# The seam between routing and experts in a one-core attention and mixture-of-experts kernel: table arithmetic moved, two token tiles transposed by TensorE

## The chip, the cores and the metric

One core of a Trainium2 chip runs the whole program. The metric is the device time of one execution in microseconds (us). The kernel before was run three times, and one more execution was profiled.

## The reference

```python
x = x + attention(layernorm(x), ctx)            # 8 x 256 tokens of 512, 32 heads, 8 groups
h = layernorm(x)                                # 2048 tokens of 512
logits = h @ gate_w.T                           # 32 experts
w = softmax(logits)[top 4 by score], normalised to sum 1
large = sum over the 4 experts of  w * (silu(h @ Wg[e]) * (h @ Wu[e])) @ Wd[e]           # 192 wide
small = the same with expert e // 2 of a second set, 128 wide
x = x + large + 0.05 * small
```

All in float32. Each token goes to four of 32 experts, so there are 8192 (token, expert) pairs.

## The kernel before

The program is three blocks, one after the other. All engines leave a block before any enters the next.

**Attention** is untouched by the change, apart from its start being of use below: TensorE begins with 20 transposes of the identity (L903) while the first inputs arrive, and then projects (L687).

**Routing** (`route`) gives every (token, expert) pair a place. The pairs of one expert fill slots of 128 rows; an expert has at least one slot, and there are at most 96 (`NS`). VectorE finds the top four of 16 tiles of 128 tokens, counts, and works out each pair's place: row within the slot (`rf`, negated) and slot number (`qf`). Then a table row by slot is built by TensorE (L1303): for each of the 16 tiles and each of the 4 choices one matmul of a 128 x 128 matrix `rown` (token number where the row matches) with a 128 x 96 matrix `ohq` (1 where the slot matches), all 64 summed in `tab_ps`. Tile t's matmuls wait for its `rown` and its `ohq`. VectorE makes `ohq` for all 16 tiles (L1420). `rown` comes in two ways: for the first `COMPARED` = 10 tiles ScalarE makes it alone, with four Abs and one Relu (`rows`, L1167 and L1170); for the other six VectorE compares (`ohr`, L1415) and ScalarE scales by the token number (`numbers`, L1151). Before `ohr`, VectorE computes small tables (L1405 to L1412): `cum_i`, `more` and `turns` (loop counts), and `slot_e` and `slot_buf` (each slot's expert and weight buffer). After the table's last matmul it copies `tab_ps` to `tabf` (L1424) and derives from it, in four more instructions, the token numbers `tok` for the gathers and the destination rows `dst` for the adds (L1426 to L1429). Here `done(...)` means that VectorE waits for that instruction's own end before it goes on.

**Experts** (`experts`) runs the slots, 78 in these inputs. For slot s, with buffers alternating by parity:

- GpSimd gathers 128 rows of 544 numbers (the token's x and its 32 expert weights) from `xd` to `xg` with an indirect DMA (L1517); token numbers come from `tok`.
- x has to be turned to lie with its 512 features on the partitions. For slot 0 TensorE does it: four transposes (L1663) into `xt_ps`, and one copy by ScalarE (L1578) to `xT`. For all others VectorE transposes 32 x 32 blocks (`turn`, L1619), ScalarE's queue issues four DMAs that move the blocks (`x_move`, L1557, `stage<-xb`), and VectorE copies into `xT` (`place`, L1626).
- TensorE multiplies `xT` by the gate weights (`g_ps`) and the up weights (`u_ps`): `gate_up`, L1678, eight instructions each. ScalarE applies silu (L1562), VectorE multiplies silu, up and weight (`gated`, L1631 and L1633), TensorE transposes the product (L1687), VectorE copies it (`at_evac`, L1597), TensorE multiplies by the down weights (`down`, L1695), ScalarE copies the result (`y_evac`, L1568) and GpSimd adds it to the rows of `out` with an indirect DMA (L1531).

Order on TensorE for slot s: transposes of slot s - 1's product, `gate_up(s)`, `down(s - 1)`. On ScalarE: silu(s), `x_move(s + 3)`, `y_evac(s - 1)`. On VectorE: weight of s + 1, `place(s + 1)`, `turn(s + 3)`, `gated(s)`, `at_evac(s)`. Ahead of the slots TensorE does 16 transposes of the identity (`keep_clock(16)`, L1669), whose results nobody reads, then the four of slot 0's x. GpSimd gathers slots 0 and 1 at once, slot 2 once the x of slot 0 is transposed, slot 3 once `turn(1)` is done, and so on. Weights of an expert (2 MB) lie in one of four buffers; SyncE's queue loads the next ones (L990) each time TensorE is through with an expert.

Of the kernel before, what the change touches and what calls it, by code (L numbers as in the profile page):

```python
# [14 lines left out]
P = 128  # L15
# [958 lines left out]
NW = 4  # L974
# [3 lines left out]
COMPARED = 10  # L978
# [14 lines left out]
def route(nc, gw, gw_loaded, xs, ident, new, xd, out, tabs, wts, W, w_loaded, kept, xd_stored):  # L993
# [4 lines left out]
    tok, dst, slot_e, slot_buf, cum_i, turns = tabs  # L998
    with ExitStack() as ctx:
# [27 lines left out]
        none = sb("none", [P, 1], F32)  # L1027
# [21 lines left out]
        tabf, empty, far = sb("tabf", [P, NS], F32), sb("empty", [P, NS], F32), sb("far", [P, NS], F32)  # L1049
# [258 lines left out]
        def _(dve):  # L1308
# [113 lines left out]

            dve.wait_ge(tab_full, 1)
            done(dve.tensor_copy(tabf[:, :], tab_ps[:, 0:NS]))  # L1424

            done(dve.tensor_scalar(empty[:, :], tabf[:, :], 0.0, none[:, :], ALU.is_equal, ALU.mult))  # L1426
            dve.tensor_scalar(tok[:, 0:NS], tabf[:, :], 1.0, 1.0, ALU.max, ALU.subtract)
            done(dve.tensor_tensor(far[:, :], tabf[:, :], empty[:, :], ALU.add))
            done(dve.tensor_scalar(dst[:, :], far[:, :], 1.0, None, ALU.subtract))  # L1429


def experts(nc, ident, xd, out, tabs, wts, W, w_loaded):
# [3 lines left out]
    tok, dst, slot_e, slot_buf, cum_i, turns = tabs  # L1436
    with ExitStack() as ctx:
# [3 lines left out]

        idx = [sb(f"gidx{i}", [P, 1], U32) for i in range(2)]
# [12 lines left out]
        xt_ps = ps("xt_ps", [P, 512])  # L1455
# [6 lines left out]
        xt_full, x0_ready, turned, copied, gu_full = (sem(n) for n in ("xt_full2", "x0_ready", "turned", "copied",  # L1462
                                                                       "gu_full"))
        x_ready = [sem(f"x_ready{i}") for i in range(2)]
        wn_ready, wt_ready = sem("wn_ready"), sem("wt_ready")
        sg_ready, a_ready, at_full, at_empty = sem("sg_ready"), sem("a_ready"), sem("at_full"), sem("at_empty")
# [5 lines left out]
        def moved(s, p):  # L1472

            return (s - p) * (QB * DMA // 2) + p * QB * DMA
# [25 lines left out]
        @block.gpsimd  # L1500
        def _(pool):
            def gather(s, p):

                if isinstance(s, int) and s == 2:
                    pool.wait_ge(xt_full, 1)
                elif not (isinstance(s, int) and s < 2):
                    pool.wait_ge(turned, s - 2)
                if not (isinstance(s, int) and s < 2):
                    pool.wait_ge(wn_ready, s - 1)
                if isinstance(s, int) and s < 4:  # L1510
                    rows = tok[:, s:s + 1]
# [8 lines left out]
            def add(s, p):  # L1520


                pool.tensor_copy(yidx[p][:, :], dst[:, bass.ds(s, 1)]).then_inc(yi_ready, 1)
# [24 lines left out]

        @block.scalar
        def _(act):  # L1550
            def x_move(s, p):

                act.wait_ge(turned, s)
                if not (isinstance(s, int) and s < 3):
                    act.wait_ge(copied, s - 2)
                for i in range(QB):
                    act.dma_start(stage[p][:, i, :, :].rearrange("m c r -> m (c r)"),  # L1557
                                  xb[p][i * Q:(i + 1) * Q, :]).then_inc(x_ready[p], DMA)

            def silu(s, p):  # L1560
                act.wait_ge(gu_full, s + 1)
                act.activation(sg[p][:, :], g_ps[p][:, 0:IW], ACT.Silu).then_inc(sg_ready, 1)  # L1562

            def y_evac(s, p):
                act.wait_ge(slots_done, s + 1)
                if not (isinstance(s, int) and s < 2):
                    act.wait_ge(y_added, (s - 1) * DMA)
                act.copy(yb[p][:, :], y_ps[:, :]).then_inc(y_empty, 1)  # L1568

            def slot(s, p, first=False):  # L1570
                silu(s, p)
                x_move(s + 3, 1 - p)
                if not first:
                    y_evac(s - 1, 1 - p)

            act.activation(first[:, :], ident[:, 0:1], ACT.Silu).then_inc(passed, 1)
            act.wait_ge(xt_full, 1)
            act.copy(xT[0][:, :, :], xt_ps[:, :].rearrange("p (c t) -> p c t", c=C)).then_inc(x0_ready, 1)  # L1578
            x_move(1, 1)
            x_move(2, 0)  # L1580
            slot(0, 0, first=True)
            slot(1, 1)
            n, last = count(act)
            with act.Fori(1, NS // 2) as i:
                with act.If(i < n):
                    slot(i * 2, 0)
                    slot(i * 2 + 1, 1)
            y_evac(last + 1, 1)
            for p in range(2):
                act.wait_ge(x_ready[p], n * (QB * DMA) + QB * DMA)  # L1590
                act.sem_inc(passed, 1)

        @block.vector
        def _(dve):
# [19 lines left out]
            def turn(s, p):  # L1614

                weight_next(s, p)
                if not (isinstance(s, int) and s < 3):
                    dve.wait_ge(x_ready[p], moved(s - 2, p))
                dve.transpose(xb[p][:, :], xg[p][:, 0:D].rearrange("t (c q j) -> t j c q", c=C, j=QB)).then_inc(turned, 1)  # L1619

            def place(s, p):

                dve.wait_ge(x_ready[p], moved(s, p))
                if not (isinstance(s, int) and s < 2):
                    dve.wait_ge(gu_full, s - 1)
# [24 lines left out]
            slot(0, 0)  # L1650
            slot(1, 1)
# [7 lines left out]
        def _(pe):  # L1659
            def transpose_x0():  # L1660
                pe.wait_ge(x_loaded[0], DMA)
                for c in range(C):
                    m = pe.transpose(xt_ps[:, c * P:(c + 1) * P], xg[0][:, c * P:(c + 1) * P], ident[:, :])  # L1663
                m.then_inc(xt_full, 1)

            def keep_clock(n):

                for _ in range(n):
                    pe.transpose(xt_ps[:, 0:P], ident[:, :], ident[:, :])  # L1669

            def gate_up(s, p, buf):
                if isinstance(s, int) and s == 0:
                    pe.wait_ge(x0_ready, 1)
                else:
                    pe.wait_ge(copied, s)
                for ps_, g in ((g_ps, 0), (u_ps, 1)):
                    for c in range(C):
# [22 lines left out]
            def slot(s, p, first=False):  # L1700
                e = pe.value_load(slot_e[0:1, bass.ds(s, 1)], min_val=0, max_val=E_ - 1)
                buf = pe.value_load(slot_buf[0:1, bass.ds(s, 1)], min_val=0, max_val=NW - 1)
                if not first:
# [3 lines left out]
                if not first:  # L1707
# [16 lines left out]
def build(nc, t, out):  # L1724
    xd = nc.dram_tensor("xd", (NT * P, XW), F32, kind="Internal").ap()
    with ExitStack() as ctx:
# [7 lines left out]
                sb("slot_buf", [P, NS + 6], I32), sb("cum_i", [P, E_], I32), sb("turns", [P, 2], I32))  # L1734
# [49 lines left out]
```

## Time and profile before

| what | value |
|---|---|
| median of 3 runs | 1032.56 us (1029.6 to 1033.31) |
| the profiled execution's own time | 1028.99 us |
| its span in the trace | 1027.2 us |
| mean granted TensorE clock, share of 2.4 GHz | 0.977 |
| TensorE, VectorE, ScalarE, GpSimd busy, share of the span | 95%, 54%, 31%, 29% |
| last matmul of the routing table ends | 439.62 us from the span's start |
| first matmul of slot 0's `gate_up` | 447.77 us |

The span is what the trace covers; the profiled execution's own time is 1.8 us longer. The engine that works nearly all the time is TensorE. Its granted clock is a share of 2.4 GHz: 1.00 or 0.50.

### The profile page before, as it was taken

Reading aid. Unit: us, or ns where it says so; the run is one execution under the profiler, and the core shown is the slowest. Engines: PE = TensorE matmul, PEld = TensorE weight load, DVE = VectorE, ACT = ScalarE, POOL = GpSimd, SP = SyncE. Lnnn points to the kernel's source line nnn. Section 1 sums busy time; section 2 is a strip of 40 time slices with the busy share of each in tenths; the row PEclk is TensorE's granted clock in tenths of the full one; section 3 lists DMA queues with packets and bytes.
Section 4 is the critical chain, followed back from the end, with each engine's and each line's share of the span. In section 5 each row is a group of like instructions: output and inputs, shape, how many; then the busy total and the mean of one; then the engine's idle time right before and its main releaser. Section 6 shows DMA issues by size and latency. Waiting matters only on the chain.

```text
span 1027.2 us, 18902 instructions
## 1 busy us (share of the span) xinstructions
PE 973.1 (95%) x5188; PEld 624.8 (61%) x5189; DVE 551.2 (54%) x1382; ACT 313.3 (31%) x632; POOL 299.5 (29%) x397
## 2 busy tenths in 40 slices
PE   8789999999999898489999999999999999999995
PEld 6557676676666555356666666666666666666662
DVE  5677777777767736944443434444443444444341
ACT  2245455555545554921111111111111111111111
POOL 3011101010111001233444344343444434343433
PEclk9999999999999999669999999999999999999998
DMA  6163144241323017348887998989888899889654
GB/s 225 38 170 79 59 103 104 65 111 56 89 68 94 25 48 292 129 101 201 223 237 184 273 249 222 254 219 254 211 216 222 224 244 262 217 213 258 129 110 83
DMA packets 102683, 168.51 MB, mean 164 GB/s; under 512 B 15536, under 2 KB 65840, under 8 KB 98288
## 3 DMA queue, kind: packets, MB, share of 16 engines
q1 hardware_dynamic: 36624, 103.11, 31.6%
q0 software_dynamic: 17872, 43.58, 22.8%
q10 hardware_dynamic: 48144, 21.25, 7.6%
q8 instruction: 27, 0.44, 0.2%
q14 instruction: 16, 0.13, 0.0%
HBM read 101.56 MB, written 29.36 MB: 127 GB/s over the span
## 4 chain that ended last, share of the span: by engine, by line
PE 55%; DMA 1%; issue 0%; ACTq 0%; ACT 0%; POOL 0%; DVE 0%; POOLq 0%
PE y_ps L1695 19%; PE g_ps L1678 17%; PE u_ps L1678 16%; PE at_ps L1687 2%; DMA out_x<-yb,yidx 0%; DMA xg<-xd,tok 0%; ACTq L1557 0%; POOL out_x L1531 0%; PE xt_ps L1663 0%; ACT yb L1568 0%; ACT xT L1578 0%; ACT sg L1562 0%; DVE a L1631 0%; DVE a L1633 0%; POOLq L1539 0%
## 5 line engine op out<-in xcount | busy, mean ns | idle before, releaser
L1695 PE MATMUL y_ps<-W,aT 128*128 x468 | 213.7, 592 | 0.2 <-issue 0.2
L1531 POOL DMA_INDIRECT out_x<-yb,yidx x78 | 124.9, 1601 | 252.7 <-ACT yb L1568 129.5
L519 DVE TENSOR_REDUCE mx<-s 128x2 f32<-128x512 f32 x256 | 163.4, 682 | 59.2 <-PE s L710 58.5
L1678 PE MATMUL g_ps<-W,xT 128*128 x624 | 183.2, 437 | 0.9 <-ACT xT L1578 0.9
L398 ACT ACTIVATE pt<-stp 128x512 f32<-128x512 f32 x256 | 139.0, 596 | 142.0 <-PE stp L724 141.3
L1678 PE MATMUL u_ps<-W,xT 128*128 x624 | 181.4, 434 | 0.0
L1678 PEld LDWEIGHTS u_ps<-W,xT 128*128 128x128 f32 x624 | 119.1, 191 | 49.9 <-issue 0.8
L1695 PEld LDWEIGHTS y_ps<-W,aT 128*128 128x128 f32 x468 | 88.8, 190 | 87.2 <-issue 75.1
L1678 PEld LDWEIGHTS g_ps<-W,xT 128*128 128x128 f32 x624 | 113.5, 192 | 39.0 <-issue 2.4
L1562 ACT ACTIVATE sg<-g_ps 128x320 f32<-128x320 f32 x78 | 34.1, 438 | 291.1 <-PE u_ps L1678 291.1
L1597 DVE COPY aT<-at_ps 128x384 f32<-128x384 f32 x78 | 43.5, 558 | 137.3 <-PE at_ps L1687 137.3
L1568 ACT COPY yb<-y_ps 128x512 f32<-128x512 f32 x78 | 45.7, 586 | 199.5 <-DMA out_x<-yb,yidx 126.4
L1631 DVE SCALAR_TENSOR_TENSOR a<-u_ps,wt,sg 128x192 f32<-128x192 f32 x78 | 32.6, 417 | 131.2 <-ACT sg L1562 131.2
L1517 POOL DMA_INDIRECT xg<-xd,gidx x79 | 79.6, 1007 | 64.8 <-POOL gidx L1513 63.0
L710 PE MATMUL s<-kst,qst 96*128 96x256 bf16 x512 | 81.5, 274 | 11.6 <-DVE mx L519 10.8
L1619 DVE STREAM_TRANSPOSE xb<-xg 128x512 f32<-128x512 f32 x80 | 87.4, 1092 | 0.0
L724 PE MATMUL stp<-qst,kst 98*128 98x256 bf16 x512 | 77.2, 272 | 1.9 <-DMA qst<-nm 1.6
L710 PEld LDWEIGHTS s<-kst,qst 96*128 96x128 bf16 x512 | 43.6, 97 | 52.6 <-DVE mx L519 26.1
L740 PE MATMUL ov<-pt,vx 128*32 128x256 f32 x1024 | 68.5, 385 | 2.1 <-ACT xo L382 2.0
L724 PEld LDWEIGHTS stp<-qst,kst 98*128 98x128 bf16 x512 | 48.8, 97 | 14.8 <-issue 4.6
L1687 PEld LDWEIGHTS at_ps<-ident,a 128*128 128x128 f32 x234 | 30.2, 141 | 43.9 <-issue 42.1
L679 PE MATMUL side<-xnT,Wq 128*128 128x256 f32 x224 | 55.5, 389 | 0.0
(210 smaller groups left out, 898.1 us busy)
## 6 DMA issues: line engine op xcount, KB each, us to landing
W<-in_wts SPq DMA_DIRECT2D x32, 1280.0 KB, 7.9
W<-in_wts SPq DMA_DIRECT2D x32, 768.0 KB, 5.7
stage<-xb ACTq DMA_DIRECT2D x320, 64.0 KB
qst<-q SPq DMA_DIRECT2D x42, 256.0 KB, 5.0
xs<-in_x SPq DMA_DIRECT2D x8, 512.0 KB, 3.7
ctxT<-in_ctx SPq DMA_DIRECT2D x8, 512.0 KB, 4.1
out_x<-xs SPq DMA_DIRECT2D x16, 256.0 KB, 2.2
kst<-k SPq DMA_DIRECT2D x48, 64.0 KB, 2.3
```

What stands on the lines that cost most here:

```text
L398: act.activation(pt[g % 2][:, 2 * (j % 2) + r, :, :], stp[n % STP][:, :, :], ACT.Exp, scale=DH ** -0.5).then_inc(exp_done, 1)
L519: dve.tensor_reduce(mx[j // CH % 2][:, h:2 * G:G], s1[r][:, :, :], AX.X, ALU.max)\
L679: m = pe.matmul(side[:, k * S:(k + 1) * S], Wq[:, c, (2 * n + k) * P:(2 * n + k + 1) * P], xnT[:, c, :], start=(c == 0), stop=(c == C - 1))
L710: m = pe.matmul(s1[r][:, t, :], qst[b % 2][0:ROWS_QK, head(j, r), t * P:(t + 1) * P], kst[b % 2][0:ROWS_QK, head(j, r) // C, :], start=Tru ...
L724: m = pe.matmul(stp[n % STP][:, t, :], kst[b % 2][0:ROWS_ST, head(j, r) // C, t * P:(t + 1) * P], qst[b % 2][0:ROWS_ST, head(j, r), :], st ...
L740: m = pe.matmul(ov[c * VW:(c + 1) * VW, g % 2, :], vx[b % 2][:, t, g % 2 * C + c, :], pt[(b * G + g) % 2][:, c, t, :], start=(t == 0), sto ...
L1517: pool.indirect_dma_start(xg[p][:, :], None, xd[:, :], bass.IndirectOffsetOnAxis(rows, 0))\
L1531: pool.indirect_dma_start(out[:, :], bass.IndirectOffsetOnAxis(yidx[p][:, :], 0), yb[p][:, :], None, compute_op=ALU.add).then_inc(y_added, ...
L1619: dve.transpose(xb[p][:, :], xg[p][:, 0:D].rearrange("t (c q j) -> t j c q", c=C, j=QB)).then_inc(turned, 1)
L1678: m = pe.matmul(ps_[p][:, 0:IW], xT[p][:, c, :], W[:, bass.ds(buf, 1), (2 * c + g) * IW:(2 * c + g + 1) * IW] .rearrange("p a f -> p (a f) ...
L1687: m = pe.transpose(at_ps[:, c, :], a[p][:, c * P:(c + 1) * P], ident[:, :])
L1695: m = pe.matmul(y_ps[:, :], aT[p][:, c, :], W[:, bass.ds(buf, 1), GW + c * D:GW + (c + 1) * D].rearrange("p a d -> p (a d)"), start=(c == ...
```

## The change

- VectorE's small tables (`cum_i`, `more`, `turns`, `slot_e`, `slot_buf`) are computed after the 16 `ohq` instead of before the `ohr`, with three waits on itself in place of five.
- `COMPARED` is 9: the tenth tile's `rown` also comes from VectorE's comparison and ScalarE's scaling.
- `tok` is computed straight from `tab_ps`. `empty`, `far` and `dst` are computed in the experts block, after its start; the first add waits for `dst`. `tabf` and `none` are handed over.
- The x of slot 1 too is transposed by TensorE and copied by ScalarE, as slot 0's was; `xt_ps` has two buffers. Slot 1 has no `turn`, `x_move` or `place`. The gather of slot 3 waits for the transposes of slot 1.
- `keep_clock(24)` in place of 16, and the x of slots 0 and 1 is transposed before `gate_up(0)`.
- TensorE transposes slot 0's product between the gate and the up matmuls of slot 1, and no longer ahead of both.
- The first two slots are written out by hand on ScalarE and VectorE: ScalarE does both copies, silu(0), `x_move(2)`, silu(1), `x_move(3)`, `x_move(4)`, `y_evac(0)`. The loop over the other slots is as before.

```diff
-COMPARED = 10
+COMPARED = 9
...
             done(dve.tensor_copy(jf[:, :, :], ji[:, :, :]))
-            done(dve.tensor_copy(cum_i[:, :], cum[:, :]))
-            done(dve.tensor_scalar(more[:, :], cum_i[:, E_ - 1:E_], 1, None, ALU.add))
-            done(dve.tensor_scalar(turns[:, 0:1], more[:, :], 1, None, ALU.arith_shift_right))
-            dve.tensor_scalar(turns[:, 1:2], turns[:, 0:1], 2, 2, ALU.mult, ALU.subtract)
-            dve.wait_ge(ends_full, 1)
-            done(dve.tensor_scalar(sef[:, :], cnt_ps[:, E_:E_ + NS], float(E_ - 1), None, ALU.min))
-            done(dve.tensor_copy(slot_e[:, 0:NS], sef[:, :]))
-            dve.tensor_scalar(slot_buf[:, 0:NS], slot_e[:, 0:NS], NW - 1, None, ALU.bitwise_and)
-
             for t in range(COMPARED, NT):
...
+            dve.wait_ge(ends_full, 1)
+            dve.tensor_copy(cum_i[:, :], cum[:, :])
+            done(dve.tensor_scalar(sef[:, :], cnt_ps[:, E_:E_ + NS], float(E_ - 1), None, ALU.min))
+            dve.tensor_scalar(more[:, :], cum_i[:, E_ - 1:E_], 1, None, ALU.add)
+            done(dve.tensor_copy(slot_e[:, 0:NS], sef[:, :]))
+            dve.tensor_scalar(turns[:, 0:1], more[:, :], 1, None, ALU.arith_shift_right)
+            done(dve.tensor_scalar(slot_buf[:, 0:NS], slot_e[:, 0:NS], NW - 1, None, ALU.bitwise_and))
+            dve.tensor_scalar(turns[:, 1:2], turns[:, 0:1], 2, 2, ALU.mult, ALU.subtract)
+
             dve.wait_ge(tab_full, 1)
-            done(dve.tensor_copy(tabf[:, :], tab_ps[:, 0:NS]))
-
-            done(dve.tensor_scalar(empty[:, :], tabf[:, :], 0.0, none[:, :], ALU.is_equal, ALU.mult))
-            dve.tensor_scalar(tok[:, 0:NS], tabf[:, :], 1.0, 1.0, ALU.max, ALU.subtract)
-            done(dve.tensor_tensor(far[:, :], tabf[:, :], empty[:, :], ALU.add))
-            done(dve.tensor_scalar(dst[:, :], far[:, :], 1.0, None, ALU.subtract))
+            dve.tensor_scalar(tok[:, 0:NS], tab_ps[:, 0:NS], 1.0, 1.0, ALU.max, ALU.subtract)
+            dve.tensor_copy(tabf[:, :], tab_ps[:, 0:NS])
...
-                if isinstance(s, int) and s == 2:
-                    pool.wait_ge(xt_full, 1)
+                if isinstance(s, int) and 2 <= s < 4:
+                    pool.wait_ge(xt_full, s - 1)
                 elif not (isinstance(s, int) and s < 2):
-                    pool.wait_ge(turned, s - 2)
+                    pool.wait_ge(turned, s - 3)
...
-            act.wait_ge(xt_full, 1)
-            act.copy(xT[0][:, :, :], xt_ps[:, :].rearrange("p (c t) -> p c t", c=C)).then_inc(x0_ready, 1)
-            x_move(1, 1)
+            for p in range(2):
+                act.wait_ge(xt_full, p + 1)
+                act.copy(xT[p][:, :, :], xt_ps[p][:, :].rearrange("p (c t) -> p c t", c=C)).then_inc(x01_ready, 1)
+            silu(0, 0)
             x_move(2, 0)
-            slot(0, 0, first=True)
-            slot(1, 1)
+            silu(1, 1)
+            x_move(3, 1)
+            x_move(4, 0)
+            y_evac(0, 0)
...
+            dve.tensor_scalar(empty[:, :], tabf[:, :], 0.0, none[:, :], ALU.is_equal, ALU.mult).then_inc(empty_ready, 1)
             for p in range(2):
                 dve.memset(a[p][:, IW:IP], 0.0)
+            dve.wait_ge(empty_ready, 1)
+            dve.tensor_tensor(far[:, :], tabf[:, :], empty[:, :], ALU.add).then_inc(far_ready, 1)
+            dve.wait_ge(far_ready, 1)
+            dve.tensor_scalar(dst[:, :], far[:, :], 1.0, None, ALU.subtract).then_inc(dst_ready, 1)
             weight_next(0, 0)
             weight_now(0, 0)
-            turn(1, 1)
+            weight_next(1, 1)
             turn(2, 0)
+            gated(0, 0)
+            weight_now(1, 1)
+            turn(3, 1)
+            at_evac(0, 0)
+            weight_now(2, 0)
+            place(2, 0)
+            gated(1, 1)
+            turn(4, 0)
+            at_evac(1, 1)
...
-            slot(0, 0)
-            slot(1, 1)
...
                 for ps_, g in ((g_ps, 0), (u_ps, 1)):
+                    if g and isinstance(s, int) and s == 1:
+                        transpose_a(0, 0)
...
-                if not first:
+                if not (isinstance(s, int) and s < 2):
                     transpose_a(s - 1, 1 - p)
...
-            keep_clock(16)
-            transpose_x0()
-            slot(0, 0, first=True)
+            keep_clock(24)
+            for p in range(2):
+                transpose_x(p)
+            slot(0, 0)
             slot(1, 1)
```

## Rows read from the trace of the kernel before

**Rows 1.** The page: busy time of each engine, share of the span.
```profile
PE 973.1 (95%) x5188; PEld 624.8 (61%) x5189; DVE 551.2 (54%) x1382; ACT 313.3 (31%) x632; POOL 299.5 (29%) x397
```

**Rows 2.** Stretches: length, busy of PE, PEld, DVE, ACT, POOL, granted clock, DMA.
```profile
436.00:438.00 2.00, 2.00 (x20) 1.31 (x18) 2.00 (x6) 2.00 (x4) 0.00 (x0) 0.50 0.70 110
...
452.00:454.00 2.00, 2.00 (x5) 1.20 (x4) 0.43 (x1) 0.00 (x0) 1.18 (x2) 0.58 0.46 110
...
456.00:458.00 2.00, 1.51 (x7) 1.18 (x8) 1.32 (x6) 0.00 (x0) 0.98 (x1) 1.00 0.39 91
```

**Rows 3.** Chain that ended last, 441 to 470 us: start, length, what.
```profile
442.19 3.55 DMA xg<-xd,tok
...
445.79 1.13 PE xt_ps L1663 x4
...
446.94 0.59 ACT xT L1578
...
447.77 4.63 PE g_ps L1678 x8
...
455.29 0.45 ACT sg L1562
...
456.49 0.55 PE at_ps L1687 x3
...
461.39 2.58 PE y_ps L1695 x6
464.30 2.15 PE g_ps L1678 x8
```

**Rows 4.** Timeline, 426 to 441 us: start, length, engine, line, what.
```profile
426.24 0.18 DVE L1405 CAST cum_i<-cum 128x32 int32<-128x32 f32 x1
...
427.56 3.69 DVE L1415 TENSOR_TENSOR ohr<-iota_n,rf 128x512 f16<-128x512 f16 x6
...
431.42 7.58 DVE L1420 TENSOR_TENSOR ohq<-iota_q,qf 128x384 f16<-128x384 f16 x16
432.12 7.50 PE L1303 MATMUL tab_ps<-ohq,rown 128*128 128x96 f16 x64 [8.18 <-DVE ohq L1420]
...
433.28 1.26 ACT L1167 ACTIVATE away<-iota_r,rf 128x128 f16<-128x128 f16 x4
...
435.29 3.77 ACT L1151 ACTIVATE rown<-ohr,number 128x512 f16<-128x512 f16 x6
...
439.66 0.26 DVE L1424 COPY tabf<-tab_ps 128x96 f32<-128x96 f32 x1 [0.66 <-PE tab_ps L1303]
...
440.67 0.21 DVE L1429 TENSOR_SCALAR dst<-far 128x96 uint32<-128x96 f32 x1
```

**Rows 5.** Timeline, transposes of the identity at the start and at the seam.
```profile
1.59 4.53 PE L903 MATMUL turn<-ident 128*128 128x128 f32 x20 [1.59 <-POOL ident L276]
6.67 1.99 PE L687 MATMUL turn<-ctxT,Wk 128*128 128x256 f32 x8 [0.56 <-DMA Wk<-in_wk]
...
441.43 3.65 PE L1669 MATMUL xt_ps<-ident 128*128 128x128 f32 x16 [1.80 <-PEq L999]
```

**Rows 6.** Timeline, 447 to 458 us: how x comes to its place.
```profile
447.34 0.15 DVE L1603 COPY wn<-xg 128x1 f32 x1 [1.06 <-DMA xg<-xd,tok]
...
448.52 5.93 ACTq L1557 DMA_DIRECT2D stage<-xb  x8
...
450.75 0.15 DVE L1603 COPY wn<-xg 128x1 f32 x1 [2.26 <-DMA xg<-xd,tok]
450.82 1.08 DVE L1619 STREAM_TRANSPOSE xb<-xg 128x512 f32<-128x512 f32 x1
...
453.42 0.43 DVE L1626 COPY xT<-stage 128x512 f32<-128x512 f32 x1 [1.42 <-DMA stage<-xb]
...
455.38 2.53 ACTq L1557 DMA_DIRECT2D stage<-xb  x4
```

**Rows 7.** Waits of SyncE's queue, 400 us to the end: us, times, longest.
```profile
SPq L990 <- PE y_ps L1695: 450.6, 56, 28.6
```

More of the change, by code:

```diff
@@ L993, in route @@
 def route(nc, gw, gw_loaded, xs, ident, new, xd, out, tabs, wts, W, w_loaded, kept, xd_stored):
-    tok, dst, slot_e, slot_buf, cum_i, turns = tabs
+    tok, dst, slot_e, slot_buf, cum_i, turns, tabf, none = tabs
     with ExitStack() as ctx:
@@ L1026, in route @@
         ohr = sb("ohr", [P, NT - COMPARED, K_, P], F16)
-        none = sb("none", [P, 1], F32)
         number, minus = sb("number", [P, NT], F32), sb("minus", [P, NT], F32)
@@ L1048, in route @@
         more = sb("more", [P, 1], I32)
-        tabf, empty, far = sb("tabf", [P, NS], F32), sb("empty", [P, NS], F32), sb("far", [P, NS], F32)
         xt_ps = [ps(f"r_xt{i}", [P, 512]) for i in range(2)]
@@ L1440, in experts @@
         sem = lambda n: ctx.enter_context(nc.semaphore(n))
+        empty, far = sb("empty", [P, NS], F32), sb("far", [P, NS], F32)
         idx = [sb(f"gidx{i}", [P, 1], U32) for i in range(2)]
@@ L1453, in experts @@
         yb = [sb(f"yb{i}", [P, D], F32) for i in range(2)]
-        xt_ps = ps("xt_ps", [P, 512])
+        xt_ps = [ps(f"xt_ps{i}", [P, 512]) for i in range(2)]
         g_ps = [ps(f"g_ps{i}", [P, 512]) for i in range(2)]
@@ L1461, in experts @@
         idx_ready, x_loaded = sem("idx_ready"), [sem(f"xg_loaded{i}") for i in range(2)]
-        xt_full, x0_ready, turned, copied, gu_full = (sem(n) for n in ("xt_full2", "x0_ready", "turned", "copied",
+        xt_full, x01_ready, turned, copied, gu_full = (sem(n) for n in ("xt_full2", "x01_ready", "turned", "copied",
                                                                        "gu_full"))
@@ L1472, in moved @@
         def moved(s, p):
-            return (s - p) * (QB * DMA // 2) + p * QB * DMA
+            return (s - p) * (QB * DMA // 2)
         @block.sync
@@ L1520, in add @@
             def add(s, p):
+                if isinstance(s, int) and s == 0:
+                    pool.wait_ge(dst_ready, 1)
                 pool.tensor_copy(yidx[p][:, :], dst[:, bass.ds(s, 1)]).then_inc(yi_ready, 1)
@@ L1551, in x_move @@
             def x_move(s, p):
-                act.wait_ge(turned, s)
-                if not (isinstance(s, int) and s < 3):
-                    act.wait_ge(copied, s - 2)
+                act.wait_ge(turned, s - 1)
+                if not (isinstance(s, int) and s < 4):
+                    act.wait_ge(copied, s - 3)
                 for i in range(QB):
@@ L1568, in y_evac, with slot @@
                 act.copy(yb[p][:, :], y_ps[:, :]).then_inc(y_empty, 1)
-            def slot(s, p, first=False):
+            def slot(s, p):
                 silu(s, p)
                 x_move(s + 3, 1 - p)
-                if not first:
-                    y_evac(s - 1, 1 - p)
+                y_evac(s - 1, 1 - p)
             act.activation(first[:, :], ident[:, 0:1], ACT.Silu).then_inc(passed, 1)
-            act.wait_ge(xt_full, 1)
-            act.copy(xT[0][:, :, :], xt_ps[:, :].rearrange("p (c t) -> p c t", c=C)).then_inc(x0_ready, 1)
-            x_move(1, 1)
+            for p in range(2):
+                act.wait_ge(xt_full, p + 1)
+                act.copy(xT[p][:, :, :], xt_ps[p][:, :].rearrange("p (c t) -> p c t", c=C)).then_inc(x01_ready, 1)
+            silu(0, 0)
             x_move(2, 0)
-            slot(0, 0, first=True)
-            slot(1, 1)
+            silu(1, 1)
+            x_move(3, 1)
+            x_move(4, 0)
+            y_evac(0, 0)
             n, last = count(act)
@@ L1589, in _ @@
             for p in range(2):
-                act.wait_ge(x_ready[p], n * (QB * DMA) + QB * DMA)
+                act.wait_ge(x_ready[p], n * (QB * DMA) + (1 - p) * QB * DMA)
                 act.sem_inc(passed, 1)
@@ L1616, in turn @@
                 weight_next(s, p)
-                if not (isinstance(s, int) and s < 3):
+                if not (isinstance(s, int) and s < 4):
                     dve.wait_ge(x_ready[p], moved(s - 2, p))
@@ L1623, in place @@
                 dve.wait_ge(x_ready[p], moved(s, p))
-                if not (isinstance(s, int) and s < 2):
-                    dve.wait_ge(gu_full, s - 1)
+                dve.wait_ge(gu_full, s - 1)
                 dve.tensor_copy(xT[p][:, :, :].rearrange("m c (i r) -> m c i r", i=QB),
@@ L1659, in _, with transpose_x @@
         def _(pe):
-            def transpose_x0():
-                pe.wait_ge(x_loaded[0], DMA)
+            def transpose_x(p):
+                pe.wait_ge(x_loaded[p], DMA)
                 for c in range(C):
-                    m = pe.transpose(xt_ps[:, c * P:(c + 1) * P], xg[0][:, c * P:(c + 1) * P], ident[:, :])
+                    m = pe.transpose(xt_ps[p][:, c * P:(c + 1) * P], xg[p][:, c * P:(c + 1) * P], ident[:, :])
                 m.then_inc(xt_full, 1)
@@ L1668, in keep_clock @@
                 for _ in range(n):
-                    pe.transpose(xt_ps[:, 0:P], ident[:, :], ident[:, :])
+                    pe.transpose(xt_ps[1][:, 0:P], ident[:, :], ident[:, :])
             def gate_up(s, p, buf):
-                if isinstance(s, int) and s == 0:
-                    pe.wait_ge(x0_ready, 1)
+                if isinstance(s, int) and s < 2:
+                    pe.wait_ge(x01_ready, s + 1)
                 else:
-                    pe.wait_ge(copied, s)
+                    pe.wait_ge(copied, s - 1)
                 for ps_, g in ((g_ps, 0), (u_ps, 1)):
+                    if g and isinstance(s, int) and s == 1:
+                        transpose_a(0, 0)
                     for c in range(C):
@@ L1698, in down, with slot @@
                 m.then_inc(slots_done, 1)
-            def slot(s, p, first=False):
+            def slot(s, p):
                 e = pe.value_load(slot_e[0:1, bass.ds(s, 1)], min_val=0, max_val=E_ - 1)
                 buf = pe.value_load(slot_buf[0:1, bass.ds(s, 1)], min_val=0, max_val=NW - 1)
-                if not first:
+                if not (isinstance(s, int) and s < 2):
                     transpose_a(s - 1, 1 - p)
@@ L1706, in slot @@
                 gate_up(s, p, buf)
-                if not first:
+                if not (isinstance(s, int) and s == 0):
                     down(s - 1, 1 - p, pe.value_load(slot_buf[0:1, bass.ds(s - 1, 1)], min_val=0, max_val=NW - 1))
-            keep_clock(16)
-            transpose_x0()
-            slot(0, 0, first=True)
+            keep_clock(24)
+            for p in range(2):
+                transpose_x(p)
+            slot(0, 0)
             slot(1, 1)
```

6 lines of the change are left out of this document (4 added, 2 removed).

## The prediction

> **What bounds the kernel now.** I read the page first: TensorE is busy 95% of the span, no other engine over 54% [rows 1]. Then the granted clock by stretches, since TensorE's time depends on it: 0.50 during the table's matmuls, a mean of 0.58 from 452 to 454, 1.00 afterwards [rows 2]. At levels 0.50 and 1.00 a mean of 0.58 over 2 us puts the rise near 453.7. Then the chain that ended last through the seam [rows 3]: the gather of slot 0's x, its four transposes, ScalarE's copy, slot 0's gate and up matmuls from 447.77 to 455.26, silu and gating until 456.49, and from there TensorE without a gap. From 461.39 it repeats: down 2.58, transposes 464.30 - 461.39 - 2.58 = 0.33, gate 2.15, up as much again, 7.21 us a slot. So what is taken out ahead of slot 2's gate matmuls, which start at 464.30, leaves the total, and what is taken from VectorE or ScalarE later does not. Last, the timeline of the table stage, whose end frees the gather [rows 4].
>
> **Table.** VectorE's small tables take 427.56 - 426.24 = 1.32 us ahead of the `ohr` [rows 4]. They go, and a seventh `ohr` comes, 3.69 / 6 = 0.61. So the `ohq` start 0.71 earlier and end at 438.3. TensorE follows them: its 64 matmuls took 7.50 of their 7.58 us and ended at 439.62, now 438.9. ScalarE must not be later: it spends 435.29 - 433.28 = 2.01 on the tenth tile, which goes, and 3.77 / 6 = 0.63 on one more scaling, which comes, so it ends near 437.7 instead of 439.06 and has 0.7 to spare for the last tile. Gain so far 0.71.
>
> **Block end.** The small tables now lie between 438.3 and the table's end. With three waits in place of five I take 1.05 of the 1.32 for them (bounds 0.9 and 1.3): until 439.35, which is 0.4 later than 438.9, so the table now waits for VectorE, not VectorE for the table. Then `tok` and `tabf`, like the 0.26 and 0.21 of `tabf` and `dst` and partly beside each other: 0.4, until 439.75. Before, `dst` ended at 440.88. The block ends 1.15 earlier (0.9 to 1.25). `tok` read from PSUM is not in this trace; the bounds are 0.21 and 0.26, the last being the PSUM read of `tabf`, and I take 0.26.
>
> `empty`, `far` and `dst` now run in the experts block, behind its start, together some 0.8 us of VectorE; only the add of slot 0 wants them, over 20 us later. They run from about 440.3 to 441.1, and the first gather's issue begins at 442.19 - 1.15 = 441.04 [rows 3]. No row shows such neighbours there, so the price lies between 0 and their 0.8; I take 0, as they meet for 0.1 us. The Trainium skill's page SBUF — State Buffer (Who interferes with whom) speaks against this: a VectorE copy or scalar operation that takes both ports locks GpSimd out, and with it the writing of gather descriptors. By that rule the gather would start up to 0.8 later and the total gain would be 0.8 smaller; by the sum it is unchanged.
>
> **TensorE's warm-up.** Everything at the experts' start moves by 1.15: identity transposes from 440.28, slot 0's x landed at 445.79 - 1.15 = 444.6 [rows 3], slot 1's at 447.34 - 1.15 = 446.15 [rows 6]. The 24 transposes take 3.65 / 16 = 0.228 each at the low clock [rows 5], 5.5 us together, until 445.75: at that clock they delay slot 0's x by 1.1. What matters is when the clock rises. Before, TensorE had worked with two gaps (0.7 before the x transposes, 0.8 before the gate matmuls), and the clock rose 5.9 us after the last gap. At the kernel's start, 20 transposes of the same kind ran at the low pace for 4.53 us, and the eight projection instructions from 6.67, 5.1 us after the first transpose, took 0.25 each for 256 columns, which is the full pace [rows 5]. So from an unbroken start at 440.28 I expect the rise after 4.5 to 5.9 us, 444.8 to 446.2. The change removes both gaps: 24 instead of 16 covers the gather, and slot 1's x fills the time of ScalarE's copy.
>
> Rise at 444.8: the identity transposes end at 445.3, slot 0's x at 445.75, slot 1's waits for 446.15 and ends at 446.6, and the gate matmuls, in line behind it, start at 446.65. Rise at 446.2: identity until 445.75, slot 0's x until 446.75, copy 0.59, start at 447.6. Middle 447.1. All 16 instructions then run at the full clock, 2 x 2.15 = 4.3 in place of 7.49 [rows 3]: slot 0 ends at 451.4 instead of 455.26, gain 3.85. (This holds the 1.15; the longer warm-up and slot 1's x give 0.5 of it back, the clock brings 3.2.)
>
> **Slot 1.** Before, its transposes waited for silu and gating, 1.2 us, and slot 1's gate matmuls behind them. Now slot 1's gate starts at once (its x was copied by 448), gating ends at 452.6, and the transposes fall at 453.55 without a wait. Slot 2's gate starts at 451.4 + 2.15 + 0.33 + 2.15 + 2.58 + 0.33 = 458.95 instead of 464.30: 5.35.
>
> **Slots 2 to 4, the new order.** Slot 1's four DMAs are gone, GpSimd and SyncE issue what they did. Slot 2's gather follows slot 0's transposes as before: it landed at 450.75, 3.85 after them, now 449.6 to 450.6; `turn(2)` is done by 451.7. ScalarE issues its DMAs behind silu(0), from 451.85. The first four before were issued from 448.52 and used at 453.42, 4.9 later [rows 6], so `place(2)` starts at 456.8, ahead of the 458.95 at which it is wanted. On VectorE `gated(1)` is queued behind it and ends at 458.0; TensorE wants it at 458.6. `turn(4)` follows (1.08 plus 0.3 of weight), then ScalarE's four DMAs (2.53), and only then `y_evac(0)`: done about 462.9, wanted by slot 1's down at 463.25. Slack 0.3 to 0.6 in both places; I allow 0.2 of stall. In all 5.2 (bounds 1.5 and 5.8, from the cases below and the early rise).
>
> What follows TensorE's last matmul, one copy and one add, moves with it.
>
> **Numbers.** Against the profiled execution (span 1027.2, own time 1028.99) the sum gives 1023.8. The median of the runs, 1032.56, is 3.6 above it. Other executions of before may have had their rise sooner: by the kernel start, 4.5 to 5.1 us of unbroken work would do, at 452.6 rather than 453.7, worth 0.5. Against the median I therefore take 4.7: **1027.9**, 0.46% less. A measurement of this kernel can tell about 0.5% (5.2 us) from no change, so the forecast lies just on the side of "same".
>
> **Rivals.**
> A. The clock does not rise early: transposes of this sort do not bring it up, and it rises 5.9 us into slot 0 again. For: 16 of them and 7.5 us of table matmuls did not. Against: the kernel's start. Then slot 0 starts at 447.75 and ends at 455.25, and only slot 1's wait and a part of its lead are saved: slot 2's gate at 462.8, gain 1.5, time 1031.1. Chance 0.12. By the Trainium skill's page TensorE: Matmul & The Clock Gate (What's actually happening) sustained activity of any matmuls lifts the clock, at a point that varies from run to run; by that rule this rival is out and the gain varies by some tenths.
> B. The new order costs more than it gives. Its one place is ScalarE's queue, where `y_evac(0)` stands behind `x_move(4)`, that behind `turn(4)`, `gated(1)` and `place(2)`, and so behind the landing of slot 2's blocks. From 457.1 on every us of lateness there costs one. Slot 1's down began at 468.6 before, so the kernel becomes slower when the landing comes after 462.5, 5.7 later than I take it, and measurably so 5 later still. For: the slack is tenths. Against: the DMA share at the seam is about half [rows 2]. Stall of 1 to 4: gain 1 to 4, chance 0.09, time 1030; slower by over 0.5%: 0.04, time 1038 or more.
> C. Later slots give the gain back, since weights do not come sooner. SyncE's weight loads wait 450.6 us in total for TensorE [rows 7], so they follow it. Gain 0, time 1032.5, chance 0.05.
> D. The forecast itself, gain 4.2 to 5.8: chance 0.70. A median of before that lies above its middle, or an early rise, puts a gain over 5.2 in 0.32 of all cases.
>
> **Range.** From the least gain of A, 1.5 (1031.1), to 5.8 (1026.8). The three runs spread by 3.7, with the lowest 2.96 under the median, so I reach 2.3 lower and 0.5 higher: 1024.5 to 1031.6. Same: 0.38 of D, with A, C and the milder B, 0.64; slower 0.04; faster 0.32.
>
> **What would show it.** Right: table's last matmul 0.7 earlier; VectorE's idle time before `tok` gone; 24 transposes of which the last run at half their time; granted clock 1.00 before slot 0's gate matmuls; these 4.3 us from about 447; `at_ps` of slot 0 between gate and up of slot 1; no PE wait until slot 3. Wrong: clock 0.50 until after 450 (A); PE waiting for ACT's `yb` or DVE's `xT` before slot 3 (B); PE waits on weights later (C); a first gather issued late beside `dst` (the port rule).

## The result, and the profile after

Over nine executions each, the median went from 1030.59 to 1026.59 us. The ratio is 0.9962, with a 95% interval of 0.9945 to 0.9980: faster, by 0.4%, less than the 0.5% that was set as the bound. The profiled execution took 1026.59 (span 1024.8) against 1028.99 (span 1027.2).

The two spans differ by 2.4 only, and the change gained more than that. Routing's first VectorE instruction, a memset ahead of which no line was changed, starts at 391.92 in the profile before and at 393.18 in the one after. Two stretches are therefore used below: **the seam**, from that instruction to slot 2's first gate matmul (its start as the chain gives it), and **the rest**, from there to the end of the span.

| | routing starts | seam | rest |
|---|---|---|---|
| before | 391.92 | 72.38 | 562.90 |
| after | 393.18 | 68.61 | 563.01 |

The seam is 3.77 shorter, where the prediction had 5.35 (5.2 with its allowance), and the rest is as it was. The busy shares are those of [rows 1]:

```profile
PE 974.5 (95%) x5200; PEld 627.1 (61%) x5201; DVE 548.6 (54%) x1381; ACT 312.5 (30%) x629; POOL 300.0 (29%) x397
```

The timeline of the kernel after, table and block end (start, length, engine, line, what), which answers to [rows 4, 5]:

```profile
432.69 7.51 PE L1301 MATMUL tab_ps<-ohq,rown 128*128 128x96 f16 x64 [7.48 <-ACT rown L1168]
...
434.54 4.38 ACT L1149 ACTIVATE rown<-ohr,number 128x512 f16<-128x512 f16 x7
...
439.49 0.17 DVE L1413 CAST cum_i<-cum 128x32 int32<-128x32 f32 x1
...
440.54 0.25 DVE L1422 TENSOR_SCALAR tok<-tab_ps 128x96 uint32<-128x96 f32 x1
440.70 0.25 DVE L1423 COPY tabf<-tab_ps 128x96 f32<-128x96 f32 x1
...
441.25 5.35 PE L1680 MATMUL xt_ps<-ident 128*128 128x128 f32 x24 [1.05 <-PEq L999]
441.25 0.27 DVE L1635 TENSOR_SCALAR empty<-tabf,none 128x96 f32<-128x96 f32 x1 [0.30 <-PEq L999]
...
441.85 0.21 DVE L1641 TENSOR_SCALAR dst<-far 128x96 uint32<-128x96 f32 x1
442.01 1.16 POOL L1513 DMA_INDIRECT xg<-xd,tok  x1 [15.40 <-POOLq L999]
```

Counted from routing's start, the table's first matmul is at 39.51 instead of 40.20, VectorE leaves the block at 47.77 instead of 48.96, and TensorE's first transpose is at 48.07 instead of 49.51. VectorE's small tables take 440.54 - 439.49 = 1.05, as forecast, and hold `tok` back by 0.34 behind the last table matmul.

Then the chain that ended last (start, length, what), which answers to [rows 3]:

```profile
446.60 0.57 PE xt_ps L1674 x4
447.17 0.04 issue
447.21 0.67 PE xt_ps L1674 x4
447.88 0.02 issue
447.90 0.59 ACT xT L1576
448.49 0.59 issue
449.09 2.42 PE g_ps L1691 x8
451.50 2.15 PE u_ps L1691 x8
453.66 2.15 PE g_ps L1691 x8
455.81 0.33 PE at_ps L1700 x3
456.14 2.16 PE u_ps L1691 x8
458.30 2.57 PE y_ps L1708 x6
460.87 0.38 issue
461.25 0.54 PE at_ps L1700 x3
461.79 2.19 PE g_ps L1691 x8
```

and the granted clock, against [rows 2] (length, busy of the engines, clock, DMA):

```profile
444.00:446.00 2.00, 2.00 (x12) 2.00 (x11) 0.22 (x2) 0.00 (x0) 0.44 (x1) 0.50 0.70 181
446.00:448.00 2.00, 1.83 (x11) 1.35 (x9) 0.30 (x3) 0.69 (x2) 0.56 (x1) 0.81 0.19 78
448.00:450.00 2.00, 0.91 (x4) 0.68 (x5) 0.00 (x0) 0.48 (x1) 1.35 (x2) 1.00 0.39 94
```

A mean of 0.81 over 2 us puts the rise at 446.8, 5.5 us after the first transpose; less the 1.26 by which routing started later, that is 445.5. Slot 0's 16 matmuls take 4.57 instead of 7.49, and slot 0's product is transposed between slot 1's gate and up without a wait. All this is as forecast. Two places are not. TensorE is through with slot 1's x at 447.88 and starts the gate at 449.09, though the copy of slot 0's x has long ended: the chain names ScalarE's second copy and 0.59 of "issue". And 0.38 of "issue" with slow transposes (0.54 for 0.33) stands before slot 2.

### The profile page after: what moved, and what is told of

Read it like the earlier page. It is cut to its first block, busy times and chain, and to the rows that moved or that the text cites. A ratio compares the mean times of both kernels' runs of the same rounds, so it can differ in the third digit from the quotient of the medians.

```text
span 1024.8 us, 18877 instructions
## 1 busy us (share of the span) xinstructions
PE 974.5 (95%) x5200; PEld 627.1 (61%) x5201; DVE 548.6 (54%) x1381; ACT 312.5 (30%) x629; POOL 300.0 (29%) x397
## 4 chain that ended last, share of the span: by engine, by line
PE 55%; DMA 0%; issue 0%; ACTq 0%; POOL 0%; ACT 0%; POOLq 0%
PE y_ps L1708 19%; PE g_ps L1691 16%; PE u_ps L1691 16%; PE at_ps L1700 2%; PE xt_ps L1680 1%; DMA out_x<-yb,yidx 0%; ACTq L1555 0%; POOL out_x L1529 0%; PE xt_ps L1674 0%; ACT yb L1566 0%; ACT xT L1576 0%; POOLq L1537 0%; POOLq L1543 0%; ACT sg L1560 0%; ACTq L1565 0%
## 5 line engine op out<-in xcount | busy, mean ns | idle before, releaser
L1691 PE MATMUL g_ps<-W,xT 128*128 x624 | 181.0, 433 | 1.2 <-ACT xT L1576 1.2
```

What stands on the lines that cost most here:

```text
L1691: m = pe.matmul(ps_[p][:, 0:IW], xT[p][:, c, :], W[:, bass.ds(buf, 1), (2 * c + g) * IW:(2 * c + g + 1) * IW] .rearrange("p a f -> p (a f) ...
```

## The experiments

All twelve were timed beside the kernel before, and each has a profile. Seam and rest are those of the one profiled execution, so a seam carries that execution's moment of the clock's rise.

| kernel | ratio to before, interval | seam | rest |
|---|---|---|---|
| e1_hoist0 | 0.9948, 0.9930 to 0.9966 | 67.69 | 562.89 |
| e2_hoist_all | 0.9976, 0.9963 to 0.9989 | 67.04 | 566.70 |
| e3_keep16 | 0.9980, 0.9966 to 0.9993 | 70.72 | 562.92 |
| e4_a0_first | 0.9975, 0.9964 to 0.9986 | 70.62 | 562.79 |
| e5_table_only | 0.9985, 0.9971 to 0.9998 | 70.46 | 563.03 |
| e6_x_only | 0.9984, 0.9968 to 0.9999 | 70.08 | 563.06 |
| e7_b_keep24 | 1.0015, 1.0003 to 1.0028 | 74.85 | 563.00 |
| e8_keep0 | 0.9983, 0.9972 to 0.9994 | 71.33 | 562.83 |
| e9_hoist01 | 0.9971, 0.9955 to 0.9987 | 66.99 | 565.62 |
| e10_hoist0_count | 0.9938, 0.9916 to 0.9959 | 67.22 | 562.94 |
| e11_after_again | 0.9965, 0.9952 to 0.9978 | 68.39 | 563.14 |
| e12_hoist0_again | 0.9951, 0.9933 to 0.9969 | 66.82 | 563.08 |

**What stood between slot 1's x and slot 0's gate?** Theory 1: TensorE's own register loads of slot 0's expert and weight buffer, queued behind the wait for slot 1's x. Theory 2: ScalarE's second copy, which the chain names.

`places(s)` below stands for the two `value_load` lines at the head of `slot` (slot s's expert and buffer).

```diff
             keep_clock(24)
+            first_places = places(0)
             for p in range(2):
                 transpose_x(p)
-            slot(0, 0)
+            slot(0, 0, first_places)
```

> The kernel after, with TensorE's register loads of slot 0's expert and buffer moved ahead of the wait for slot 1's x. Measure: from routing's first VectorE instruction to slot 2's first gate matmul, 72.4 us before and 68.6 after. Theory 1, the sequencer: these loads take about 1.2 us and lay uncovered between slot 1's transposes and slot 0's gate, so the gate starts within 0.2 us of the end of those transposes (it was 1.21) and the stretch is 67.6 or less. Theory 2, the copy: gate(0) waits for ScalarE's second copy, which ended 0.6 before it; then nothing moves, 68.6.

Its chain (start, length, what):

```profile
448.25 1.41 PE xt_ps L1674 x8
449.65 0.22 issue
449.88 2.42 PE g_ps L1691 x8
```

0.22 us instead of 1.21, seam 67.69, some hundredths over both marks of theory 1 and far from the 68.6 of theory 2. The gate now begins 0.23 behind the last transposes of slot 1's x, so before the second copy (0.59) can be done, and theory 2 falls. In the kernel before the same loads stood behind the transposes of slot 0's x, beside ScalarE's copy of it, and the gate began 0.24 after that copy. In e5 below, with the same order but the transposes at the high clock, the copy ended at 443.99 and the gate began at 444.56 only: there the loads already outlast the copy. The same kernel run again, beside the kernel after:

> The kernel with slot 0's loads ahead of the transposes, again, on the same chip as the kernel after. Theory 1: 0.9 us faster than the kernel after by the stretch (67.7 against 68.6), the median 0.5 to 1.5 us under it, 5 under before.

> The kernel after, again. If its profile above is typical, the stretch from routing's first VectorE instruction to slot 2's gate is 68.6 within 0.6, from there to the end 563.0, and what differs between executions lies ahead of routing: that instruction starts anywhere between 390 and 397 us. If the clock's rise makes the spread, the stretch itself moves by 1 us or more. Median 3.5 to 4.5 under before.

Seams 66.82 and 68.39, medians 1025.58 (6 executions) and 1026.45 (12) against 1029.93 of before. e1 and e12 are one kernel and their seams differ by 0.87: in e12 the 24 transposes took 4.16 us, in e1 5.35, and the granted clock rose 2.8 us after the first of them in e12, 5.9 in e1. That is the size of what the clock's moment does here. The chain of e12_hoist0_again shows what comes next:

```profile
444.37 3.58 DMA xg<-xd,tok
...
447.99 0.66 PE xt_ps L1674 x4
```

TensorE now waits 0.78 us for slot 1's x, so the gather of slot 1 ends last, and a still earlier rise would bring nothing in this order. Routing's start, with the attention code ahead of it unchanged, was anywhere from 390.21 to 397.55 in the fourteen profiles. The spread between executions is made mostly there, in attention.

**What is the gap before slot 2, and can it go too?**

```diff
             keep_clock(24)
+            known = [places(0), places(1)]
             for p in range(2):
                 transpose_x(p)
-            slot(0, 0)
-            slot(1, 1)
-            n, last = count(pe)
+            slot(0, 0, known[0])
+            n, last = count(pe)
+            slot(1, 1, known[1], known[0])
```

The last argument makes `down(0)` take slot 0's buffer from the register loaded early, instead of loading it again.

> As the run before, and also the loads for slot 1 ahead and the two loop counts loaded between slot 0 and slot 1. Theory 1: the 0.38 us gap and the slow first transposes ahead of slot 2 (0.54 for 0.33) come from the loop's own loads behind down(0) and go as well: the stretch is 67.0 (67.6 less 0.6). But four loads more ahead of the transposes may last longer than the warm-up covers; then slot 0's transposes start late. Theory 2: the gap is another wait (slot 1's gated product): no change against the run before.

The gap went, seam 67.04 as expected, and 3.7 us were lost at the other end. The chain of e2_hoist_all behind the last down of the loop:

```profile
1003.98 2.58 PE y_ps L1708 x6
1006.55 3.06 issue
1009.61 0.90 PE at_ps L1700 x3
1010.51 1.07 PE xt_ps L1680 x5
1011.58 4.62 PE y_ps L1708 x6
```

TensorE stood still for 3.06 where the kernel after had 1.23, and the last down ran at the low clock, 4.62 for 2.58. The expectation had not foreseen a loss there. Two runs took the edit apart. The first loads slot 0's and slot 1's places early and leaves the counts (its diff is to e2); the second loads slot 0's places and the counts early and leaves slot 1's places (its diff is to e1):

```diff
-            n, last = count(pe)
             slot(1, 1, known[1], known[0])
+            n, last = count(pe)
```

> The run with slot 0's and slot 1's loads ahead of the transposes, but the two loop counts loaded where they were. Two things are asked. The gap ahead of slot 2 (0.31 us idle, first transposes 0.54): if it is the sequencer's work from down(0) to the loop's first transposes and slot 1's loads were no part of it, the gap stays and the stretch is 67.7, as with slot 0's alone; if it is gone, 67.0. The tail: with the counts loaded early TensorE's sequencer idled 3.1 us at the loop's end, the clock fell and the last down took 4.6 us, 3.7 us lost from slot 2's gate to the end (566.7 against 562.9). If the early counts did that, it is 562.9 here; if slot 1's early loads did it, 566.7.

```diff
             slot(0, 0, first_places)
-            slot(1, 1)
-            n, last = count(pe)
+            n, last = count(pe)
+            slot(1, 1)
```

> Slot 0's loads ahead of the transposes and the counts loaded between slot 0 and slot 1; slot 1's loads where they were. If the counts' place takes the gap ahead of slot 2 away: stretch 67.0; if it also causes the loss in the tail: 566.7 from slot 2's gate to the end, else 562.9.

TensorE's timeline of e9_hoist01, and below it that of e10_hoist0_count (idle time before and its end in brackets):

```profile
460.04 0.54 PE L1700 MATMUL at_ps<-ident,a 128*128 128x128 f32 x3 [0.29 <-issue]
...
1011.44 0.55 PE L1700 MATMUL at_ps<-ident,a 128*128 128x128 f32 x3 [3.07 <-issue]
```

```profile
459.77 0.49 PE L1700 MATMUL at_ps<-ident,a 128*128 128x128 f32 x3
460.10 2.32 PE L1691 MATMUL g_ps<-W,xT 128*128 x8
...
1009.24 0.54 PE L1700 MATMUL at_ps<-ident,a 128*128 128x128 f32 x3 [1.22 <-issue]
```

and the granted clock at the loop's exit in e9_hoist01:

```profile
1010.00:1012.00 2.00, 0.56 (x5) 0.56 (x6) 0.00 (x0) 0.00 (x0) 1.62 (x1) 1.00 0.04 12
1012.00:1014.00 2.00, 1.90 (x7) 1.04 (x6) 0.56 (x1) 0.00 (x0) 0.00 (x0) 0.57 0.88 104
```

With the counts early the gap before slot 2 is gone and the tail is as before; with them left, it stays. So the counts' loads behind slot 1 made the gap. The loss in the tail goes with what e2 and e9 have and e1, e10 and e12 have not: slot 1's places loaded early, and `down(0)` without a load of its own. The runs do not separate these two, nor the place of the loads from what it does to the code behind, so why the loop's exit takes 1.8 us more is open. The clock fell 2.1 us into the stop in e2; in e9 the mean of 0.57 puts the fall near 1012.3, when TensorE had been at work again for 0.8 us. e10, with 0.9938 (0.9916 to 0.9959) from four executions, has the lowest median measured, 1024.13, and that with a late rise in its profile (24 transposes in 5.36 us); its interval overlaps that of e1.

**What does the warm-up bring?** Rival A's question.

```diff
-            keep_clock(24)
+            keep_clock(16)
```

> The kernel after with 16 identity transposes in place of 24. If the unbroken start raises the clock: TensorE idles about 0.8 us before slot 0's x, the rise comes later than 447 (in that execution's time), part of slot 0's gate and up runs at 0.50, the stretch is 1 to 2 us longer than 68.6. If the 24 only delay slot 0's x: the stretch is shorter by up to 1.1 us.

> The kernel after without identity transposes. TensorE idles until slot 0's x lands; the clock is still 0.50 for all or most of slot 0. If the clock is what the change brings: stretch about 3 us longer than 68.6, near 71.5. If the order and the missing waits bring it: under 69.5.

(e8 leaves the line out.) TensorE's timeline of e3_keep16 has slot 0 as:

```profile
449.87 4.63 PE L1691 MATMUL g_ps<-W,xT 128*128 x8 [0.74 <-ACT xT L1576]
454.29 2.50 PE L1691 MATMUL u_ps<-W,xT 128*128 x8
```

With 16 the gate begins at 55.81 from routing's start, in the kernel after at 55.91: the eight further transposes delay nothing, since slot 1's x lands later anyhow. But slot 0 then takes 6.92 us in place of 4.57, and 7.44 without any. So the 24 are worth 2.1 to 2.3 us of seam over 16 (1 to 2 had been expected), and 16 only 0.6 over none. e3 is also rival A played out, the new order with a late clock: a gain of 1.66 in the seam, where the prediction had 1.5.

**Does the warm-up help the old order?**

> The kernel before with 24 identity transposes in place of 16 and nothing else. Slot 0's x is transposed about 1.2 us later. If the unbroken work raises the clock: rise near the end of the 24, slot 0's gate and up in 4.3 to 5 us instead of 7.5, the stretch 70.5 to 71 (72.4 + 0.8 less 2.5 to 3). If transposes of the identity do not raise it: the stretch 73.2 or more.

It made the kernel slower, 1.0015 (1.0003 to 1.0028), by an interval that only just leaves 1 out; seam 74.85. By its length alone the expectation would have read it as a clock that does not rise, and the profile shows that it did. The timeline of e7_b_keep24 (the kernel before with `keep_clock(24)`):

```profile
455.02 4.63 ACTq L1557 DMA_DIRECT2D stage<-xb  x7
455.59 2.31 PE L1678 MATMUL u_ps<-W,xT 128*128 x8
...
459.15 0.43 DVE L1626 COPY xT<-stage 128x512 f32<-128x512 f32 x1 [1.96 <-DMA stage<-xb]
459.69 0.44 ACT L1562 ACTIVATE sg<-g_ps 128x320 f32<-128x320 f32 x1 [6.97 <-issue]
...
459.99 1.07 DVE L1619 STREAM_TRANSPOSE xb<-xg 128x512 f32<-128x512 f32 x1
460.98 0.37 DVE L1631 SCALAR_TENSOR_TENSOR a<-u_ps,wt,sg 128x192 f32<-128x192 f32 x1
...
461.67 0.90 PE L1687 MATMUL at_ps<-ident,a 128*128 128x128 f32 x3 [3.77 <-DVE a L1633]
462.37 4.47 PE L1678 MATMUL g_ps<-W,xT 128*128 x8
```

The clock came up 3.6 us after the first transpose, slot 0 ran in 4.6 us and was through at 457.9. Then TensorE waited 3.77 us: silu(0) stood on ScalarE behind eight DMA issues (the first row shows the last seven), `gated(0)` on VectorE behind `place(1)`, which waited for the blocks of slot 1's x, and behind `turn(3)`. The clock was granted at a mean of 0.72 from 460 to 462, so it fell near 460.9 with TensorE idle since 457.9, and slot 1's gate ran at half pace, 4.47. In the kernel before the low clock in slot 0 had hidden most of this chain: there TensorE waited 1.24 for it, and the transposes of slot 0's product began at 64.57 from routing's start, here at 64.12.

**The two halves.** The table part alone, and the change without it:

> The kernel before with the table part alone (small tables late, COMPARED 9, token numbers straight from the table, destinations in the experts block), x of slot 1 by VectorE as before, 16 identity transposes. By the forecast's step the experts start 1.15 us earlier and the stretch from routing's first VectorE instruction to slot 2's gate is 72.4 - 1.15 = 71.2, with up to 0.6 either way for the moment of the clock's rise. If the port rule holds, the first gather's issue starts later than 0.76 us after TensorE's first transpose in the block (0.76 in both traces) and the gain is under 0.6.

> The kernel after with the table part undone (table, COMPARED 10 and destinations as before). If the parts add: 68.6 + 1.15 = 69.8 for the stretch. If the earlier start was what brought the clock up in time: over 70.5.

The edit of e5, as against before (e6 is its reverse, made to the kernel after; the small tables' lines are those of the change):

```diff
-COMPARED = 10
+COMPARED = 9
...
+            dve.tensor_copy(cum_i[:, :], cum[:, :])
...
-            done(dve.tensor_copy(tabf[:, :], tab_ps[:, 0:NS]))
-            done(dve.tensor_scalar(empty[:, :], tabf[:, :], 0.0, none[:, :], ALU.is_equal, ALU.mult))
-            dve.tensor_scalar(tok[:, 0:NS], tabf[:, :], 1.0, 1.0, ALU.max, ALU.subtract)
-            done(dve.tensor_tensor(far[:, :], tabf[:, :], empty[:, :], ALU.add))
-            done(dve.tensor_scalar(dst[:, :], far[:, :], 1.0, None, ALU.subtract))
+            dve.tensor_scalar(tok[:, 0:NS], tab_ps[:, 0:NS], 1.0, 1.0, ALU.max, ALU.subtract)
+            dve.tensor_copy(tabf[:, :], tab_ps[:, 0:NS])
```

Alone they give 1.9 and 2.3 of seam, together 3.8 to 4.0. e6's 70.08 lies between its two marks, 0.3 from the plain sum, with the clock up 4.0 us after the first transpose; within what the clock's moment does, the parts add. e5's 70.46 is 0.7 under the expected 71.2. There the 16 transposes, 3.27 us long, did bring the clock up, at 441.0; it fell at 444.4, near the end of the second of two waits, 1.16 and 1.20 long, and came back at 447.8. In e5 slot 0 was through at 60.5 from routing's start, 2.8 earlier than before, and slot 1's chain let go of it at 62.65, as its timeline shows:

```profile
450.32 0.43 DVE L1624 COPY xT<-stage 128x512 f32<-128x512 f32 x1 [1.84 <-DMA stage<-xb]
450.98 0.44 ACT L1560 ACTIVATE sg<-g_ps 128x320 f32<-128x320 f32 x1 [6.99 <-PE u_ps L1681]
...
451.18 1.07 DVE L1617 STREAM_TRANSPOSE xb<-xg 128x512 f32<-128x512 f32 x1
452.17 0.38 DVE L1629 SCALAR_TENSOR_TENSOR a<-u_ps,wt,sg 128x192 f32<-128x192 f32 x1
...
452.86 0.55 PE L1690 MATMUL at_ps<-ident,a 128*128 128x128 f32 x3 [2.12 <-DVE a L1631]
```

**The place of the transposes.**

```diff
                 for ps_, g in ((g_ps, 0), (u_ps, 1)):
-                    if g and isinstance(s, int) and s == 1:
-                        transpose_a(0, 0)
...
-                if not (isinstance(s, int) and s < 2):
+                if not (isinstance(s, int) and s < 1):
                     transpose_a(s - 1, 1 - p)
```

> The kernel after with the transposes of slot 0's product ahead of slot 1's gate again. By the forecast's step these wait 1.2 us for silu and gating: PE idle of 1.2 before them, stretch 69.8. If the wait is covered otherwise: 68.6.

Seam 70.62, but in this execution the table's first matmul was already at 40.65 from routing's start instead of 39.51, ahead of the edit; less that, 69.5. From slot 0's gate to slot 2's it took 13.63 against 12.70, 0.93 more: the expected wait is there with 1.24, and 0.3 comes back, since no gap stands before slot 2 in this profile. That the wait gives the sequencer time for the counts' loads is argued, not shown.

## Why the prediction came out as it did

It forecast 4.7 us under the median of before and the nine executions gave 4.0; the seam, which is free of attention's spread, gave 3.8 to 4.0 against 5.2. That 4.7 and 4.0 lie near each other is in part luck: the sum itself was 5.35, and two deductions of 0.2 and 0.5, for a stall and for an earlier rise in other executions, stood where the loss turned out to be something else. The forecast time, 1027.9, was reckoned from a median of before of 1032.56; with nine executions that was 1030.59. The 1.58 by which the seam missed the sum are 0.73 up to slot 0's gate and 0.85 from there to slot 2's. Point by point:

- **Table, 0.71**: right, 0.69. ScalarE's `rown` ended 1.3 ahead of the table.
- **Block end, 1.15**: VectorE leaves the block 1.19 earlier, with the small tables at 1.05 and 0.34 of them behind the table, as forecast. TensorE's start gained 1.44, 0.25 more than the sum had: from VectorE's last write to the first transpose it took 0.30 where it had taken 0.55. `dst` carried a wait of VectorE on itself, `tabf` does not; that this is the 0.25 is argued, not shown.
- **The port rule** (the Trainium skill, SBUF — State Buffer, Who interferes with whom): no price was seen. The first gather's row starts 0.76 behind the first transpose in both kernels and lasts 1.16 in both. But VectorE's last destination write ended at 442.06 and the gather's row began at 442.01, so the two hardly met and the trace does not test the rule.
- **The clock**: that transposes of the identity bring it up from an unbroken start is right, and so is the moment in this profile, 5.5 us after the first (4.5 to 5.9 forecast). As a range it was too late and too narrow: in the ten profiles with 24 transposes, which took 4.16 to 5.36 us, the rise came 2.8 to 5.9 us after the first, in five of them before 4.5. By the Trainium skill's page TensorE: Matmul & The Clock Gate (What's actually happening) the moment moves from run to run. The traces agree; between e1 and e12 that was worth 0.9 of seam.
- **"The gate matmuls, in line behind it, start at 446.65", middle 447.1**: the step that failed. Less the 1.26 by which this execution ran late ahead of routing, the gate began at 447.8. The sum had TensorE's instructions, but not its sequencer's two register loads, which had lain beside the copy. They cost 1.0 (e1), of which the 0.25 gained at the block's end gives some back, so the start is 0.73 late. A further 0.3 is the first gate group, 2.42 for the 2.15 taken from a running stream.
- **Slot 1, "without a wait"**: right, 453.66 to 458.30 as worked out. But then **"0.33" ahead of slot 2** was 0.38 + 0.54: the second uncovered stretch of the sequencer, the loop's counts (e10).
- With both moved the seam is 67.22 (e10), and the prediction's 458.95 is 67.03 counted from routing's start. So the two stretches of the sequencer account for nearly all of the miss. That the rest is only 0.2 is in part luck: the block's end gained 0.25 more than forecast, and the first gate group took 0.27 more.
- **What the slot 1 part is worth.** The forecast put 1.2 on it, for the missing wait, and 3.2 on the clock. The runs show that this split is wrong. In the old order an earlier clock was worth at most 0.5 (e5: 1.9 of seam with 1.44 from the table part, and slot 0 in 6.2 us instead of 7.5) or cost 2.5 (e7), since slot 1's x holds `gated(0)` back. With slot 1's x on TensorE the warm-up is worth 2.1 to 2.9 (e3, e8).
- **Slots 2 to 4**: no stall, as forecast. `place(2)` began at 458.07, 64.89 from routing's start, where 64.9 was forecast, but two misses cancel in that: the DMAs were issued 0.6 later and `place(2)` followed 4.4 behind instead of 4.9. `y_evac(0)` ended at 465.22, 0.9 ahead of slot 1's down. Rival B did not happen. Nor did C: the rest is 562.8 to 563.1 in all but e2 and e9.
- **"Other executions of before may have had their rise sooner", 0.5**: not shown, as before has one profile; e5, with its 16 transposes, shows that such a rise occurs. The executions differ mostly ahead of routing.

## What to carry to other kernels

When a change removes waits from the critical engine, add up what its sequencer does between them too, register loads and loop counts above all: they are free only as long as a wait or a queue of work covers them. An engine that runs slowly hides the chain behind it; before speeding it up, look when the next wait's chain would end by itself, and shorten both in one change. And where executions differ by more than the effect, measure the changed stretch from an instruction that the change cannot move.

## What the hardware showed unexpectedly

Two register loads of TensorE with the waits after them held it for 1.0 us. Loading slot 1's two registers earlier, ahead of a loop, together with one load fewer in `down(0)`, went with a stop of TensorE of 3.1 us at the loop's exit, 550 us later, in both kernels that did it (e2, e9); it was 1.2 to 1.5 in after, e1 and e10. The clock fell during the stop (e2) or 0.8 us behind it (e9), and the last down took 4.3 to 4.6 us instead of 2.6.

Transposes alone brought the granted clock from 0.50 to 1.00: in all ten profiles with 24 of the identity it rose before TensorE had done anything else in the experts block, 2.8 to 5.9 us after the first of them. The table's 64 matmuls, 7.5 us long and 1.05 us or more ahead of them, left it at 0.50 in all fourteen profiles.
